# Neighbourhood attention: heads on their own rows and columns of TensorE, with three unused matmuls per dilated tile

### What is the reference?

```python
def _na(q, k, v, kern, dil):
    ih = _na_idx(Hh, kern, dil)
    iw = _na_idx(Ww, kern, dil)
    kn = k[:, :, ih, :, :][:, :, :, :, iw, :]
    attn = jnp.einsum('bnhwc,bnhxwyc->bnhwxy', q, kn)
    a = jax.nn.softmax(attn.reshape(*attn.shape[:4], -1), axis=-1).reshape(attn.shape)
    vn = v[:, :, ih, :, :][:, :, :, :, iw, :]
    return jnp.einsum('bnhwxy,bnhxwyc->bnhwc', a, vn)
...
lepe = _dw(qkv[:, 2 * c:], lepe_w, lepe_b, 2)
...
v = _na(q, k, v, 7, 1)
v = _na(q, k, v, 9, 6)
res = res + lepe
```

### Which lines change?

- Queries are copied whole, `[96, NQ]`, by GpSimd (`QC`); the three copies per tile by ScalarE or VectorE and the zero fill are gone.
- A score matmul takes the head's 32 rows of `QC` and of the keys. The three of a tile stand behind all three masks, each in a PSUM bank of its own, in both attentions (the dilated one had one bank for all three heads and one mask matmul).
- In the dilated attention an unused bf16 matmul of 128 x 128 by 512 columns is issued ahead of each mask.
- The mix has values as weights (32 columns) and probabilities as moving data; head h lands on partitions 32h to 32h+31, with channels on partitions.
- The reciprocal of the sums is widened to `[NQ, 96]`, transposed by TensorE, copied by ScalarE (`RT`), and VectorE multiplies the mix by it straight into the result. The transpose of the output and its copy are gone.

```diff
-                        pe.wait_ge(placed, 3 * n + 3)
-                        if which == 2:
-
-                            at_least(pe, exped, 3 * (n - 2) + 3)
-                            pe.matmul(PS[0:NQ, 4 + n % 2, 0:HEADS * NK].rearrange("q (h k) -> q h k", h=HEADS),
-                                      identb[0:NQ, 0:NQ],
-                                      mask[:, n * NK:(n + 1) * NK].rearrange("q (h k) -> q h k", h=1)
-                                      .broadcast_to([NQ, HEADS, NK]), start=True, stop=False)
+                        pe.wait_ge(placed, n + 1)
                         for h in range(HEADS):
-                            if which == 1:
-
-                                at_least(pe, exped, 3 * (n - 1) + h + 1)
-                                pe.matmul(score(n, h), identb[0:NQ, 0:NQ], mask[:, n * NK:(n + 1) * NK],
-                                          start=True, stop=False)
-                            pe.matmul(score(n, h), QT[n % 3][:, h, :], window(Kp3, Kp, 1, n), start=False,
-                                      stop=which == 1 or h == HEADS - 1).then_inc(scored, 1)
+                            at_least(pe, exped, 3 * (n - (1 if which == 1 else 2)) + h + 1)
+                            if which == 2:
+                                pe.matmul(PS[0:128, 4 * (n % 2) + h, 0:512], identb[:, :], warm[:, :], start=True, stop=True)
+                            pe.matmul(score(n, h), identb[0:NQ, 0:NQ], mask[:, n * NK:(n + 1) * NK], start=True, stop=False)
+                        for h in range(HEADS):
+                            pe.matmul(score(n, h), QC[n % 3][head(h), :], window(Kp3, Kp, 1, n)[head(h)], start=False,
+                                      stop=True).then_inc(scored, 1)
...
+                    def turn_r(n):
+                        pe.wait_ge(inverted, n + 1)
...
+                        pe.transpose(turned_r(), rinv[:, n % 2, :], w("ident")[0:NQ, 0:NQ]).then_inc(r_turned, 1)
...
-                            for h in range(HEADS):
-                                for m, k in enumerate(KC):
-                                    ins = pe.matmul(PS[0:NQ, 7, 32 * h:32 * h + 32], PT[n % 2][0:k, h, NQ * m:NQ * m + NQ],
-                                                    VT[n % 2][0:k, m, 32 * h:32 * h + 32],
-                                                    start=(m == 0), stop=(m == NP - 1))
-                        if n >= 1:
-                            ins = pe.transpose(PS[0:96, 7, 128:128 + NQ], ON[(n - 1) % 2][:, :], w("ident")[0:NQ, 0:NQ])
+                        for m, k in enumerate(KC):
+                            for h in range(HEADS):
+                                ins = pe.matmul(PS[head(h), 7, 0:NQ], VT[n % 2][0:k, m, head(h)],
+                                                PT[n % 2][0:k, h, NQ * m:NQ * m + NQ], start=(m == 0), stop=(m == NP - 1))
...
+                    def keep_r(n):
+                        act.wait_ge(r_turned, n + 1)
+                        at_least(act, read_out, n - 1)
+                        nc.scalar.activation(RT[n % 2][:, :], turned_r(), ACT.Copy).then_inc(r_kept, 1)
...
+                    def invert(n):
+                        dve.wait_ge(exped, 3 * n + 3)
+                        at_least(dve, r_turned, n - 1)
+                        dve.reciprocal(rinv[:, n % 2, :].rearrange("q (h a) -> q h a", h=HEADS),
+                                       rsum[:, n % 3, :].rearrange("q (h a) -> q h a", a=1).broadcast_to([NQ, HEADS, HD]))\
+                            .then_inc(inverted, 1)
```

More of the change, by code:

```diff
@@ L348, in _ @@
                             .then_inc(dve_ev, 1)
-        gathered = cleared = placed = scored = v_turned = v_kept = maxed = exped = None
+        gathered = placed = scored = v_turned = v_kept = maxed = exped = inverted = r_turned = r_kept = None
         p_turned = p_kept = mixed = read_out = tapped = act_tapped = pool_tapped = None
         def new_attention():
-            nonlocal gathered, cleared, placed, scored, v_turned, v_kept, maxed, exped
+            nonlocal gathered, placed, scored, v_turned, v_kept, maxed, exped, inverted, r_turned, r_kept
             nonlocal p_turned, p_kept, mixed, read_out, tapped, act_tapped, pool_tapped
             phases[0] += 1
[L358 to L361, removed]
+            gathered, placed, scored, v_turned, v_kept, maxed, exped, inverted, r_turned, r_kept,\
+                p_turned, p_kept, mixed, read_out, tapped, act_tapped, pool_tapped = [sem(f"{n}_{phases[0]}") for n in (
+                    "gathered", "placed", "scored", "v_turned", "v_kept", "maxed", "exped", "inverted", "r_turned", "r_kept",
+                    "p_turned", "p_kept", "mixed", "read_out", "dve_tapped", "act_tapped", "pool_tapped")]
         def at_least(eng, s, n):
@@ L400, in score, with turned_r @@
             def score(n, h):
-                return PS[0:NQ, h, 0:NK] if which == 1 else PS[0:NQ, 4 + n % 2, NK * h:NK * h + NK]
+                return PS[0:NQ, h if which == 1 else 4 * (n % 2) + h, 0:NK]
             def turned(h, k, piece):
                 return PS[0:k, 4 + h, NQ * piece:NQ * piece + NQ] if which == 1 else PS[0:k, 3, C + NQ * h:C + NQ * h + NQ]
+            def turned_r():
+                return PS[0:96, 4, NQ * NP:NQ * NP + NQ] if which == 1 else PS[0:96, 3, C + NQ * HEADS:C + NQ * HEADS + NQ]
             with ExitStack() as tmp:
-                QT = [sbuf(tmp, f"QT{n}", [C, HEADS, NQ]) for n in range(3)]
                 VR = [sbuf(tmp, f"VR{n}", [C, NK]) for n in range(3)]
@@ L415, in attention @@
                 rsum = sbuf(tmp, "rsum", [NQ, 3, HEADS])
-                rinv = sbuf(tmp, "rinv", [NQ, 2, HEADS])
-                ON = [sbuf(tmp, f"ON{n}", [NQ, C]) for n in range(2)]
+                rinv = sbuf(tmp, "rinv", [NQ, 2, C])
+                QC = [sbuf(tmp, f"QC{n}", [C, NQ]) for n in range(3)]
+                RT = [sbuf(tmp, f"RT{n}", [C, NQ]) for n in range(2)]
                 block = tmp.enter_context(nc.Block())
@@ L421, in attention, with head @@
                 PT = [t[:, NP * C:].rearrange("p (h q) -> p h q", h=HEADS) for t in PVT]
[L423 to L426, removed]
+                def head(h):
+                    return slice(32 * h, 32 * h + 32)
                 def tile_taps(taps, n):
@@ L446, in gather, with place @@
                                          window(Vp3, Vsrc, 0, n)).then_inc(gathered, 1)
+                    def place(n):
+                        at_least(pool, scored, 3 * (n - 3) + 3)
+                        pool.tensor_copy(QC[n % 3][:, :].rearrange("c (h w) -> c h w", w=14 if which == 1 else 10), queries(n))\
+                            .then_inc(placed, 1)
                     def lepe(n):
@@ L461, in lepe @@
                                     .then_inc(pool_tapped, 1)
-                    for t in QT:
-                        pool.memset(t[:, :, :], 0.0).then_inc(cleared, 1)
+                    place(0)
                     gather(0)
+                    place(1)
                     for n in range(T):
@@ L468, in _ @@
                             gather(n + 1)
+                        if n + 2 < T:
+                            place(n + 2)
                         lepe(n)
@@ L498, in turn @@
                         at_least(pe, p_kept, n)
+                        at_least(pe, r_kept, n - 1)
                         pe.wait_ge(gathered, n + 1)
@@ L510, in turn @@
                         ins.then_inc(p_turned, 1)
+                    def turn_r(n):
+                        pe.wait_ge(inverted, n + 1)
+                        if n == T - 1:
+                            at_least(pe, p_kept, T)
+                            at_least(pe, r_kept, T - 1)
+                        pe.transpose(turned_r(), rinv[:, n % 2, :], w("ident")[0:NQ, 0:NQ]).then_inc(r_turned, 1)
                     def mix(n):
                         at_least(pe, read_out, n)
[L515 to L518, removed]
+                        pe.wait_ge(p_kept, n + 1)
+                        if which == 1:
+                            pe.wait_ge(v_kept, n + 1)
+                        for m, k in enumerate(KC):
                             for h in range(HEADS):
-                                for m, k in enumerate(KC):
-                                    ins = pe.matmul(PS[0:NQ, 7, 32 * h:32 * h + 32], PT[n % 2][0:k, h, NQ * m:NQ * m + NQ],
-                                                    VT[n % 2][0:k, m, 32 * h:32 * h + 32],
-                                                    start=(m == 0), stop=(m == NP - 1))
-                        if n >= 1:
-                            ins = pe.transpose(PS[0:96, 7, 128:128 + NQ], ON[(n - 1) % 2][:, :], w("ident")[0:NQ, 0:NQ])
+                                ins = pe.matmul(PS[head(h), 7, 0:NQ], VT[n % 2][0:k, m, head(h)],
+                                                PT[n % 2][0:k, h, NQ * m:NQ * m + NQ], start=(m == 0), stop=(m == NP - 1))
                         ins.then_inc(mixed, 1)
```

(52 more changed lines are left out.)

### Where does the old version spend its time?

One profiled execution on the slowest core, in us unless ns is written; L12 is line 12 of the kernel. 1 busy time (PEld: TensorE's weight loads), 2 busy tenths in 40 slices (PEclk: granted clock), 3 DMA queues, 4 the chain that ended last, 5 costly groups with the idle time before them and its releaser, 6 DMA issues. The chain is left out here.

```text
span 1638.2 us, 15634 instructions; the slowest of 8 cores (1622.2 to 1638.2 us)
## 1 busy us (share of the span) xinstructions
PE 1291.0 (79%) x4186; PEld 680.0 (42%) x4186; DVE 1383.3 (84%) x1616; ACT 911.8 (56%) x2367; POOL 1068.0 (65%) x631
## 2 busy tenths in 40 slices
PE   6999999999857677777777776777777677789877
PEld 3488779974413233323323222232333223333442
DVE  8588966663769999999999999999999999955557
ACT  0787855435355555565555546555565655435656
POOL 4155641100139999999999999999999999910000
PEclk9988975569879989899898999888888998899988
DMA  6000000000144445565665355445546654210000
GB/s 162 1 1 1 1 1 1 1 1 0 49 96 116 112 105 106 112 106 98 114 114 110 92 113 112 94 112 109 101 109 111 107 112 112 57 30 0 1 1 30
DMA packets 63206, 115.24 MB, mean 70 GB/s; under 512 B 3914, under 2 KB 61578, under 8 KB 62686
## 3 DMA queue, kind: packets, MB, share of 16 engines
q1 hardware_dynamic: 63118, 114.24, 33.1%
HBM read 110.61 MB, written 2.81 MB: 69 GB/s over the span
## 5 line engine op out<-in xcount | busy, mean ns | idle before, releaser
L1061 PE MATMUL PS<-Bb,WP 128*128 128x448 f32 x1344 | 645.3, 630 | 277.4 <-POOL Bb L1149 227.7
L1140 POOL TENSOR_TENSOR Bb<-DU,BR 128x896 f32<-128x896 f32 x336 | 693.8, 2094 | 5.2 <-DMA BR<-bc_rows 5.0
L1061 PEld LDWEIGHTS PS<-Bb,WP 128*128 128x128 f32 x1344 | 278.2, 218 | 642.3 <-POOL Bb L1149 278.3
L1186 DVE TENSOR_TENSOR_SCAN PS<-PS,Bb 128x898 f32<-128x898 f32 x231 | 466.5, 2019 | 6.4 <-POOL Bb L1140 3.4
L1113 ACT ACTIVATE PS<-DL,Aneg 128x449 f32<-128x449 f32 x672 | 399.4, 625 | 0.9 <-issue 0.7
L1192 DVE TENSOR_TENSOR Bb<-PS,CR 128x896 f32<-128x896 f32 x231 | 251.7, 1090 | 19.1 <-DVE PS L1186 0.5
L1149 POOL TENSOR_TENSOR Bb<-Bb,CR 128x896 f32<-128x896 f32 x105 | 202.8, 1931 | 38.8 <-ACT hc L1089 27.0
L1186 DVE TENSOR_TENSOR_SCAN Bb<-PS,Bb 128x898 f32<-128x898 f32 x105 | 211.9, 2018 | 0.0
L1089 ACT ACTIVATE hc<-PS 128x2 f32<-128x2 f32 x198 | 33.8, 171 | 297.6 <-DVE Bb L1192 297.2
L460 POOL TENSOR_TENSOR LEP<-LEP,TAP 96x448 f32<-96x448 f32 x56 | 72.1, 1288 | 74.0 <-ACT TAP L582 70.0
L1095 ACT ACTIVATE Bb<-hc 128x2 f32<-128x2 f32 x336 | 67.0, 199 | 67.0 <-DVE Bb L1192 58.7
(11 more groups left out here) (271 smaller groups left out, 1867.4 us busy)
## 6 DMA issues: line engine op xcount, KB each, us to landing
BR<-bc_rows SPq DMA_DIRECT2D x112, 448.0 KB, 5.9
CR<-bc_rows SPq DMA_DIRECT2D x112, 448.0 KB, 5.0
mask<-in_masks_dram SPq DMA_DIRECT2D x1, 1715.0 KB, 17.2
WP<-in_packed_dram SPq DMA_DIRECT2D x1, 1562.0 KB, 18.1
XP<-in_x_dram SPq DMA_DIRECT2D x1, 1176.0 KB, 10.7
xg_save<-XG SPq DMA_DIRECT2D x1, 1176.0 KB, 6.3
XG_again<-xg_save SPq DMA_DIRECT2D x1, 1176.0 KB, 7.3
out_dram<-X SPq DMA_DIRECT2D x3, 336.0 KB, 2.8
```

What stands on the lines that cost most here:

```text
L1061: ins = pe.matmul(PS[0:128, Y_BANKS[k], 0:SW], w("ident"), Bb[n % N_BB][:, j, 1:], start=(first and j == 0), stop=(g == NGN - 1 and j == G ...
L1140: pool.tensor_tensor(Bb[n % N_BB][:, :, 1:], DU[:, slot:slot + 1, :].broadcast_to([128, GN, SW]), BR[:, j % N_ROWS, :, :], ALU.mult).then_ ...
L1186: dve.tensor_tensor_scan(b if on_pool(n) else a, a, b, 0.0, ALU.mult, ALU.add).then_inc(scanned, 1)
```

### How fast was the old version?

| what | value |
|---|---|
| median of 3 runs | 1642.08 us |
| profiled execution, slowest core | 1640.05 us |
| its span | 1638.2 us |
| TensorE busy over the span | 1291.0 us (79%) |
| VectorE busy | 1383.3 us (84%) |
| ScalarE busy | 911.8 us (56%) |
| first attention, in the trace | about 100 to 240 us |
| dilated attention, in the trace | about 242 to 352 us |

### Faster or slower?

Faster: a run takes 1.6% less time than it did.

The changed kernel took 1615.28 us (median, 1612.36 to 1616.23) against 1641.79 us for the kernel before, a ratio of 0.9835 with a 95% interval of 0.9801 to 0.987: 26.5 us less. That is 1.65% faster, within the 2% to which the prediction gave 0.42; it gave 0.45 to a larger gain.

The account below looks back on a forecast made before the run. The prediction took the dilated attention as bound by TensorE, busy throughout at 0.50 of its clock. It took 28 us off there and 3 us off the first attention: 1642 - 28 - 3 = 1611 us, between 1590 and 1652 us.

Parts of the forecast that it names:

- The dilated attention gains about 28 us (110 to about 82): Dilated attention: 36 tiles go from 110 us to 79 us and some for fill, about 28 us less.
- The added dense matmuls lift the clock: Dilated attention: the added dense matmuls were expected to lift TensorE's clock from 0.50 (1.2 GHz).
- ScalarE's loop then sets the pace, at 2.2 us a tile, with TensorE at 1.8: Dilated attention: ScalarE's copies, exponentials and last transposes take 2.2 us a tile; TensorE's tile 1.8 us at full clock.
- Were the clock to stay at half, a tile would need 3.6 us, twice the 1.8, and the kernel lose 20: Dilated attention: with the clock still at 0.50, TensorE's tile needs 3.6 us, 20 us more in all.
- If the heads don't overlap but the clock rises, 2.5 us a tile: Dilated attention: without overlap of heads but with a higher clock, about 2.5 us a tile, total near 1620 us.
- The first attention gains 3 us, as VectorE loses an operation: First attention: VectorE loses one read-out operation of three, GpSimd gains a copy; 3 us taken off.
- The first attention falls to half clock in stretches: First attention: with fewer columns streamed, it falls to half clock in stretches too.
- the strongest way to the other side: Both attentions: dilated clock stays at 0.50, 20 us more, and the first falls to half in stretches; near 1665 us.

### Why the total was right and two of its steps were not

The main cause of the 26.5 us is the packing of heads in the dilated attention (with the new form of the mix that goes with it), helped by the clock. With the unused matmuls left out the dilated tile took 2.50 us at a granted clock of 0.50, against 3.06 before at the same clock; with the unused matmuls alone, in the kernel before, it took 2.77 us at 1.00; with both 2.29 us. From the first dilated exponential to the next layer that is 173.4 us before, 153.6 with packing alone, 164.2 with the unused matmuls alone and 146.5 us with both. The totals show less of it: without the unused matmuls the kernel took 1637.13 us in the median and 1622.36 at the least, and the kernel before with nothing but them added took 1636.24, against 1643.2 for the kernel before, measured beside both. That packing is the larger part holds for this stage; in the medians of the totals the two parts alone are alike.

- **The dilated attention gains about 28 us (110 to about 82).** Right: 26.9 us on the slowest cores, 35 tiles in 80.2 us against 104.9.
- **The added dense matmuls lift the clock.** Right: 1.00 over the whole stage with them, 0.50 with them left out, 1.00 again when they were put into the kernel before.
- **ScalarE's loop then sets the pace, at 2.2 us a tile, with TensorE at 1.8.** This step failed: the mis-sized term is TensorE's tile, 2.29 us and not 1.8. The unused matmuls were priced rightly at 0.64 us (three took 290.31 - 289.66 = 0.65 in the kernel before with nothing else added), so 1.16 were left for the rest, and it took about 1.64: scores 0.52, transposes of values and probabilities 0.39, mix 0.30, the reciprocals' transpose 0.18, masks about 0.25. ScalarE's loop was sized well, at about 2.1 us by the estimate from the tile's rows, with 0.17 us of slack behind TensorE. That the stage still gained what was forecast is luck: the two terms lie within 0.2 us of each other, and the wrong one was taken.
- **Were the clock to stay at half, a tile would need 3.6 us, twice the 1.8, and the kernel lose 20.** Not seen in that form, since wherever the unused matmuls were present the clock was up. Without them, at half clock, a tile took 2.50 us, where 3.6 less 1.28 for the unused matmuls gives 2.32. The doubling is what fails: the packed scores took 0.59 us at half clock and 0.52 at full, so the rest of the tile went from 2.50 to 1.64 and not to half.
- **If the heads don't overlap but the clock rises, 2.5 us a tile.** The heads do overlap: in the first attention three heads' scores lasted 1.28 us together and one head's 1.27 us alone, and in the dilated one a tile's scores fell from 1.09 to 0.59 us at the same clock. The nearest kernel, the one before with the unused matmuls, took 2.77 us.
- **The first attention gains 3 us, as VectorE loses an operation.** Wrong. On the median core it went from 168.6 to 172.5 us, and from 164.1 on the three cores that had full clock before. VectorE did lose a copy of 0.26 us a tile, but its reciprocal went from 0.16 to 0.74 us, as it now computes 96 columns instead of 3; this cost stood nowhere in the prediction. With the narrow one back the stage took 167.6 us, so the wide one explains 3.4 to 4.9 us. The remaining 3.5 to 5 us against a full-clock core stay open. One candidate, not shown, is that all masks now stand ahead of the first score: TensorE stood 13.6 us ahead of them, between 90 and 230 us, until exponentials were done. The old order could not test it, because it undoes the packing: the stage took 231 to 238 us.
- **The first attention falls to half clock in stretches (part of the strongest way to the other side).** This came true, 0.67 to 0.76 against 0.86 to 1.00 before, and cost little. Before, it did cost: where core 7's clock was 0.71, TensorE was busy for all of 20 us and VectorE for only 15.42, against 19.86 at 1.00. After, at 0.66, TensorE has 18.08 of 20 us and VectorE 18.98, and cores at 0.67 and 0.76 differ by about 1 us. Lifting the clock to 0.83 to 0.90 with more unused matmuls left the stage at 174.3 us, but these also take TensorE's time.
- **Why the total came out all the same.** The slowest core counts, and before it was one whose clock had fallen in the first attention, 174.1 us against 164.0 on the quickest. The change made all cores alike at 172 to 173, so the step that missed cost the total next to nothing. The prediction did not foresee this; it is luck.

The page "TensorEngine Tiling (Array Packing)" of the Trainium skill, under "Key Properties", says that different tiles of the array work in parallel and that a change of tiling mode drains the engine. The traces agree with the first and fit the second: three heads' scores lasted 1.28 us together and 1.27 us each when a mask over the whole array stood between them, and a mask with a score over 32 rows took 1.61 us where one with a score over 96 rows took 1.17, at the same clock of 0.50.

### What carries over to other kernels?

Packing matmuls onto separate rows paid here only while they stood next to each other, so issue the full-array work first and then the packed group, even if the first of them has to wait longer. And when a step is estimated at two clocks, take each part from rows: not every part halves. Separate what packing gives from what the clock gives with a run of each alone, since unused matmuls can lift the clock and still be the smaller part. A broadcast pulled through a costly operation (here a reciprocal over 96 columns with only 3 different values) is paid by the column.

### What was not expected of the hardware?

- The dilated scores over 96 rows take 1.09 us a tile at a granted clock of 0.50 and 1.08 at 1.00, while the mix next to them goes from 0.90 to 0.47. Packed onto 32 rows they go from 0.59 to 0.52. Why the clock hardly matters to them was not tried; their moving data, the keys, is read with a stride of 6, which the mix's is not.
- TensorE can be busy for 20.00 of 20 us and still be granted 0.50 (the dilated attention before). With three 512-column bf16 matmuls added to a tile, and TensorE as busy, it was granted 1.00.
- Alternating a mask over 112 rows with scores over 32 rows costs 0.44 us more a head, at a clock of 0.50, than with scores over 96 rows (1.61 against 1.17 us).
- A reciprocal of 112 x 3 takes 0.16 us and one of 112 x 96 0.74 us, (743 - 165) / 93 = 6.2 ns a column; the multiply of 112 x 96 in the kernel before takes 0.26 us in all, at most 2.7 ns a column. The Trainium skill, page "VectorE: DVE Perf Modes", section "First, the fixed hardware budget", calls the reciprocal an iterative divide with a repeat count of 8; a price by the column more than twice that of a multiply agrees with it.
